# DLRM tower on eight cores: nine instead of seven one-hot tables, 34 instead of 38 gathers, and the ids in the area of the first weights

## Chip, cores and metric

The kernel runs as one program on all 8 cores of a Trainium2 chip. The batch of 2048 rows is split, so each core has 256 rows and all tables and weights of its own. The metric is device microseconds (us) of the slowest core. Names of engines: PE is TensorE, DVE is VectorE, ACT is ScalarE, POOL is GpSimd, SP issues most plain DMAs.

## The reference

```python
e = jnp.stack([tbl_0[ids[:, 0]], ..., tbl_25[ids[:, 25]]], axis=1)      # 2048 x 26 x 128
all_emb = jnp.concatenate([bottom_output[:, None, :], e], axis=1)       # 27 features
gram = jnp.einsum('bfd,bgd->bfg', all_emb, all_emb)
z = gram[:, _TRIU_I, _TRIU_J]                                           # 351 pairs
h = jnp.concatenate([z, r_bottom_output], axis=1)                       # 479 wide
h = jnp.maximum(h @ W_top1 + b_top1, 0.0)                               # 512
h = jnp.maximum(h @ W_top2 + b_top2, 0.0)                               # 256
y = h @ W_top3                                                          # 1
```

All is fp32. Ten of the 26 tables have 1000 rows, the others 1250, 12500 or 125000.

## The kernel before

**Two ways to look up a row.** 19 tables (`GATHERED`) are read by POOL: each indirect DMA of line 294 fetches 128 rows of 512 bytes, and a memset of a spare tile (line 299) stands between two of them as a pause. `GROUPS` has 12 groups: for each tile of 128 batch rows one group of the three tables past `JOINED` = 16 (three gathers), and then blocks of 32, and at the end 16, 8 and 8, batch rows with all 16 joined tables (four, and at the end two, one and one gathers). The gathers are numbered q = 0 to 37 in that order. PE transposes what a group brought ("rows", line 356) and ACT moves it into the tile `XT` (line 623).

The other seven tables (`ONEHOT`, 1000 rows each) are looked up by products. Such a table lies as 128 partitions x 8 rows. PE spreads the ids over all partitions ("spread", line 307), ACT moves them to `ids_rel` (line 588), DVE compares them with k = 0 to 7 ("one-hot", line 493, two tables of a set at once; for set 1 ACT does two of the eight), and PE multiplies table by one-hot ("read", line 337). Table 0 of them is multiplied in fp32; the others are split into two halves in a faster format, the high one by ACT ("split", `make_hi`, line 614), the low one by DVE (`make_lo`, line 499). After a set is read, ACT moves it into `XT` (line 619). `SETS` pairs the seven as sets 0 to 3, the last with one table.

**After the lookups** PE makes the products of 27 x 26 features for four batch rows at once ("gram", line 379; 17 such steps, 0 to 7 for the first tile of 128 rows, 8 to 16 for the second), DVE and ACT each copy half of one (lines 508, 509, 630, 631), and at the end of a tile DVE transposes ("pairs"), both pack ("packs"), PE turns the packed pairs ("turn high", line 402, "turn low", line 409), and the layers follow ("bottom", line 393, and "layer 1", line 418; "layer 2", line 435; "layer 3", line 444).

**The order** is one list, `STEPS`, written by hand. PE, DVE and ACT each walk through the list and do their own part of each step, so nothing on an engine overtakes what stands ahead of it in the list. Engines wait for one another by semaphores. "gram 0" needs all sets of one-hot tables and the first gathered groups of `XT`. SP has a list of its own: ids, index, tables by `LOADS` with misc between, and after a wait for group 2's gathers the weights `w1` and `w2` (lines 274, 275). In what follows "hi4" is the high half of one-hot table 4, "lo4" the low one.

## Time and profile before

| | |
|---|---|
| time, median of 3 runs | 85.17 us (82.62 to 85.32) |
| the profiled execution | 83.22 us |
| its span on the slowest core (core 3) | 81.6 us |
| spans of the 8 cores | 78.6 to 81.6 us |
| busy | PE 66.9, DVE 39.7, ACT 41.0, POOL 56.8 us |
| HBM read | 8.01 MB |

The span is the time from the first to the last instruction of a core; the measured time has 1.6 us more around it. In the page's 40 slices (2.04 us each) POOL is at 8 or 9 tenths up to slice 31 and has nothing after, while PE has slices at 4, at 0 and at 2 in the middle of the run:

```profile
PE   2999999999999949399908977969334999799990
POOL 5189999899999989989988998998998910000000
PEclk9999999999999999999998589999995558999999
DMA  0799999995117898212112112111111110000000
```

A digit is the busy share of the slice in tenths. PEclk is the TensorE clock that was granted: 9 is full (2.4 GHz), 5 is half (1.2 GHz).

### The profile page before, as it was taken

How to read it: one execution, taken by the hardware profiler on the slowest of the kernel's cores; microseconds unless marked ns; L12 is line 12 of the kernel's file. 1: busy time of each engine (PE TensorE's matmuls, PEld its weight loads, DVE VectorE, ACT ScalarE, POOL GpSimd, SP SyncE). 2: the span in 40 equal slices, each digit the busy share in tenths (PEclk: the TensorE clock that was granted, in tenths of full speed). 3: DMA queues.
4: the chain of work that ended last, by engine and by line, in shares of the span. 5: the costliest groups of instructions: out<-in, count | busy, mean ns of one | idle time of the engine just before them, and what ended most of it. 6: DMA issues, size and time to landing. Idle time of an engine off the chain costs nothing.

```text
span 81.6 us, 1301 instructions; the slowest of 8 cores (78.6 to 81.6 us)
## 1 busy us (share of the span) xinstructions
PE 66.9 (82%) x438; PEld 61.3 (75%) x438; DVE 39.7 (49%) x93; ACT 41.0 (50%) x84; POOL 56.8 (70%) x80
## 2 busy tenths in 40 slices
PE   2999999999999949399908977969334999799990
PEld 2977689989999938389908966959224999598980
DVE  0205999999849980045413491031133044584321
ACT  4103988800999481295454493313633547953310
POOL 5189999899999989989988998998998910000000
PEclk9999999999999999999998589999995558999999
DMA  0799999995117898212112112111111110000000
GB/s 0 152 225 221 289 323 301 289 251 175 40 32 104 233 291 261 82 32 62 34 44 64 32 32 60 36 32 54 42 40 48 48 32 0 0 0 0 0 0 1
DMA packets 2536, 8.09 MB, mean 99 GB/s; under 512 B 889, under 2 KB 1018, under 8 KB 2146
## 3 DMA queue, kind: packets, MB, share of 16 engines
q1 hardware_dynamic: 1314, 5.53, 24.5%
q0 software_dynamic: 1216, 2.49, 12.2%
q8 instruction: 3, 0.05, 0.3%
q14 instruction: 3, 0.02, 0.2%
HBM read 8.01 MB, written 0.00 MB: 98 GB/s over the span
## 4 chain that ended last, share of the span: by engine, by line
POOL 60%; PE 18%; issue 9%; DMA 5%; ACT 3%; POOLq 1%; SPq 0%; DVE 0%
POOL rows L294 41%; POOL spare L299 19%; PE ps_gram L379 7%; PE ps_rows L435 4%; DMA rows<-joined,row_index 3%; DMA index<-index_parts 2%; PE ps_rows L356 2%; PE ps_h L418 2%; PE ps_onehot L418 2%; PE ps_gram L444 1%; ACT XT L623 1%; ACT gram L631 1%; ACT gram L630 1%; POOLq L298 1%; PE ps_gram L409 1%
## 5 line engine op out<-in xcount | busy, mean ns | idle before, releaser
L294 POOL DMA_INDIRECT rows<-joined,row_index x32 | 32.2, 1007 | 5.3 <-POOL spare L299 2.8
L379 PE MATMUL ps_gram<-XT 128*128 128x104 f32 x128 | 19.5, 308 | 4.2 <-ACT XT L623 3.9
L379 PEld LDWEIGHTS ps_gram<-XT 128*128 128x128 f32 x128 | 18.2, 222 | 5.2 <-ACT XT L623 4.8
L299 POOL MEMSET spare<- 128x384 f32 x37 | 17.2, 465 | 0.0
L493 DVE TENSOR_SCALAR onehot<-ids_rel 128x512 fp32r<-128x512 f32 (+1 forms) x30 | 15.2, 575 | 3.4 <-ACT ids_rel L588 3.4
L508 DVE COPY gram<-ps_gram 32x104 f32<-32x104 f32 (+1 forms) x17 | 5.3, 314 | 23.3 <-PE ps_gram L379 16.7
L337 PE MATMUL ps_onehot<-onehot,table_hi 128*128 128x256 f32 x48 | 12.1, 292 | 1.0 <-DVE table_lo L499 1.0
L623 ACT COPY XT<-ps_rows 128x512 f32<-128x512 f32 (+3 forms) x12 | 10.6, 883 | 4.5 <-PE ps_rows L356 1.8
L337 PE MATMUL ps_onehot<-onehot,table_lo 128*128 128x256 f32 x48 | 11.6, 282 | 0.0
L356 PE MATMUL ps_rows<-misc,rows 128*128 128x128 f32 x38 | 7.3, 312 | 4.9 <-issue 2.6
L630 ACT COPY gram<-ps_gram 32x104 f32<-32x104 f32 (+1 forms) x17 | 5.4, 317 | 11.0 <-PE ps_gram L379 7.2
L337 PEld LDWEIGHTS ps_onehot<-onehot,table_hi 128*128 128x128 f32 x48 | 9.1, 190 | 1.5 <-DVE table_lo L499 1.4
L356 PEld LDWEIGHTS ps_rows<-misc,rows 128*128 128x128 f32 x38 | 5.2, 164 | 5.5 <-DMA rows<-joined,row_index 2.7
L337 PEld LDWEIGHTS ps_onehot<-onehot,table_lo 128*128 128x128 f32 x48 | 9.2, 191 | 0.0
L315 PE MATMUL ps_rows<-h 128*128 128x128 f32 x36 | 7.2, 383 | 1.5 <-DVE h L478 1.5
L315 PEld LDWEIGHTS ps_rows<-h 128*128 128x128 f32 x36 | 6.8, 290 | 2.1 <-issue 2.1
L499 DVE TENSOR_TENSOR table_lo<-table,table_hi 128x1024 fp32r<-128x1024 f32 x6 | 7.1, 1214 | 1.3 <-ACT table_hi L614 1.3
L294 POOL DMA_INDIRECT rows<-alone,index x6 | 5.8, 974 | 2.7 <-DMA index<-index_parts 1.9
L619 ACT COPY XT<-ps_onehot 128x512 f32<-128x512 f32 (+1 forms) x4 | 3.9, 972 | 7.4 <-PE ps_onehot L337 5.7
L614 ACT CAST table_hi<-table 128x1024 fp32r<-128x1024 f32 x6 | 6.2, 1060 | 0.4 <-DMA table<-small 0.3
L509 DVE COPY gram<-ps_gram 32x104 f32<-32x104 f32 (+1 forms) x17 | 5.4, 320 | 0.2
L631 ACT COPY gram<-ps_gram 32x104 f32<-32x104 f32 (+1 forms) x17 | 5.4, 320 | 0.2
(48 smaller groups left out, 69.5 us busy)
## 6 DMA issues: line engine op xcount, KB each, us to landing
table<-small SPq DMA_DIRECT2D x2, 1024.0 KB
table<-small SPq DMA_DIRECT2D x3, 512.0 KB, 4.7
w_sb<-w SPq DMA_DIRECT2D x1, 1024.0 KB, 7.8
rows<-joined,row_index POOLq DMA_INDIRECT x32, 2.6
w_sb<-w SPq DMA_DIRECT2D x1, 512.0 KB
misc<-misc_in SPq DMA_DIRECT2D x1, 200.5 KB, 7.4
rows<-alone,index POOLq DMA_INDIRECT x6
index<-index_parts SPq DMA_DIRECT2D x1, 38.0 KB, 1.9
```

The source lines that it names most:

```text
L294: nc.gpsimd.indirect_dma_start(rows[:, q, :], None, source, bass.IndirectOffsetOnAxis(ap=row, axis=0)).then_inc(rows_ready[n], 16)
L299: nc.gpsimd.memset(spare[:, :], 0.0).then_inc(pause_over, 1)
L315: nc.tensor.matmul(ps_rows[0][:, 0:TILE], h2[:, 0, 0, :], h2[:, 0, 0, :], start=True, stop=True)
L337: last = nc.tensor.matmul(ps_onehot[p % 2][:, i * B:(i + 1) * B], part[:, k * D:(k + 1) * D], onehot[0:VP, p % RING, k, i, :].bitcast(dt), ...
L356: last = nc.tensor.transpose(ps_rows[n % 2][:, i * 128:(i + 1) * 128], rows[:, gather + i, :], ident[:, :])
L379: last = nc.tensor.matmul(ps_gram[v % 2][:, i * S * GW:(i + 1) * S * GW], four.rearrange("p s f -> p (s f)"), four[:, :, 1:F], start=True, ...
L493: last = nc.vector.tensor_scalar(onehot[0:VP, p % RING, k, 0:size, :], ids_rel[0:VP, SETS[p][0]:SETS[p][-1] + 1, :], float(k), None, ALU.i ...
L499: nc.vector.tensor_tensor(table_lo[0:VP, slot, :], table[0:VP, n, :], table_hi[0:VP, slot, :].bitcast(fp32), ALU.subtract).wait_op(hi_made ...
L614: nc.scalar.copy(table_hi[0:VP, before % SPLIT_RING, :], table[0:VP, n, :]).wait_op(table_ready[LOAD_OF[n]], 16, GE).then_inc(hi_made, 1)
L623: nc.scalar.copy(dst, src).wait_op(rows_full[n % 2], n // 2 + 1, GE).then_inc(rows_moved[n % 2], 1)
L630: nc.scalar.copy(*blocks[0]).wait_op(gram_full, v + 1, GE)
L631: nc.scalar.copy(*blocks[1]).then_inc(gram_moved[v % 2], 1)
```

## The change

Tables 21 and 22, of 1000 rows each, move from the gathered to the one-hot tables. There are now nine one-hot tables in five sets (the last with one table), with two more loads' worth of table (1 MB a core), and 17 gathered ones, of which one stands outside the joined 16. The first group of each tile so has one gather instead of three, and there are 34 gathers; all other groups keep their size. The gathers of the first tile's blocks get numbers lower by two, those of the second tile's blocks numbers lower by four. `STEPS` gets the spread, one-hot, splits and read of the added set. To have room for two more tables, `ids_in` and `ids_f` have no tiles of their own: they lie in `w1_sb`, and the load of `w1` waits until all sets are spread. The fifth spread writes the bank of the first, so it waits until ACT has moved that one.

```diff
-ONEHOT = [6, 7, 8, 9, 10, 12, 16]
+ONEHOT = [6, 7, 8, 9, 10, 12, 16, 21, 22]
...
-LOADS = [[0], [1], [2, 3], [4, 5], [6]]
+LOADS = [[0], [1], [2, 3], [4, 5], [6, 7], [8]]
...
-STEPS = [("spread", 0), ("spread", 1), ("one-hot", 0), ("split", 1), ("spread", 2), ("spread", 3), ("one-hot", 1),
+STEPS = [("spread", 0), ("spread", 1), ("one-hot", 0), ("split", 1), ("spread", 2), ("spread", 3), ("spread", 4), ("one-hot", 1),
          ("warm", 12), ("split", 2), ("split", 3),
          ("read", 0), ("rows", 0), ("place bottom", 0), ("one-hot", 2), ("split", 4), ("split", 5), ("read", 1), ("rows", 1),
-         ("one-hot", 3), ("split", 6), ("read", 2), ("rows", 2), ("read", 3), ("rows", 3),
+         ("one-hot", 3), ("split", 6), ("split", 7), ("read", 2), ("rows", 2), ("one-hot", 4), ("split", 8), ("read", 3), ("rows", 3),
+         ("read", 4),
          ("gram", 0), ("gram", 1), ("gram", 2), ("gram", 3), ("gram", 4), ("rows", 4), ("gram", 5), ("gram", 6), ("gram", 7),
...
-        ids_in = sb("ids_in", [NO + 1, B + NO * 128], i32)
-        ids_f = sb("ids_f", [NO + 1, B])
...
+        w1_flat = w1_sb.rearrange("p c n -> p (c n)")
+        ids_in = w1_flat[0:NO + 1, 0:B + NO * 128].bitcast(i32)
+        ids_f = w1_flat[0:NO + 1, B + NO * 128:B + NO * 128 + B]
...
-        ps_ids = ps_h1[0:2] + ps_gram
+        ps_ids = ps_h1[0:2] + ps_gram + ps_h1[0:1]
...
             sp.wait_ge(rows_ready[2], GROUPS[2][1] * 16)
+            sp.wait_ge(ids_spread, len(SETS))
             sp.dma_start(w1_sb[:, :, :].rearrange("p c n -> p (c n)"), w1).then_inc(w1_ready, 16)
...
                 if p == 0:
                     pe.wait_ge(ids_ready, 16)
+                if p == 4:
+                    pe.wait_ge(ids_rel_made, 1)
```

On DVE, the last part of the one-hot work before the change, from the one-hot of set 2 up to the first gram copy:

```order
L493 TENSOR_SCALAR onehot<-ids_rel 128x512 [waits ids_rel_made]
L493 TENSOR_SCALAR onehot<-ids_rel 128x512 x7
L499 TENSOR_TENSOR table_lo<-table,table_hi 128x1024 [waits hi_made] x2
L493 TENSOR_SCALAR onehot<-ids_rel 128x256 [waits ids_rel_made,table_used]
L493 TENSOR_SCALAR onehot<-ids_rel 128x256 x7
L499 TENSOR_TENSOR table_lo<-table,table_hi 128x1024 [waits hi_made]
L508 COPY gram<-ps_gram 32x4x26 [waits gram_full]
```

The same stretch of DVE after the change:

```order
L499 TENSOR_SCALAR onehot<-ids_rel 128x512 [waits ids_rel_made]
L499 TENSOR_SCALAR onehot<-ids_rel 128x512 x7
L505 TENSOR_TENSOR table_lo<-table,table_hi 128x1024 [waits hi_made] x2
L499 TENSOR_SCALAR onehot<-ids_rel 128x512 [waits ids_rel_made,table_used]
L499 TENSOR_SCALAR onehot<-ids_rel 128x512 x7
L505 TENSOR_TENSOR table_lo<-table,table_hi 128x1024 [waits hi_made] x2
L499 TENSOR_SCALAR onehot<-ids_rel 128x256 [waits ids_rel_made,table_used]
L499 TENSOR_SCALAR onehot<-ids_rel 128x256 x7
L505 TENSOR_TENSOR table_lo<-table,table_hi 128x1024 [waits hi_made]
L514 COPY gram<-ps_gram 32x4x26 [waits gram_full]
```

Set 3 has become 512 wide, and a low half, the one-hot of set 4 and its low half stand between it and the first gram copy.

On PE, the start of the program before the change (the spreads write `ps_h` and `ps_gram`, the warm-up products `ps_rows`):

```order
L307 MATMUL ps_h_0<-ids_f,ids_in 128x256
L307 MATMUL ps_h_1<-ids_f,ids_in 128x256 x2
L307 MATMUL ps_gram<-ids_f,ids_in 128x256 x3
L315 MATMUL ps_rows<-h 128x128 x12
L337 MATMUL ps_onehot<-onehot,table 128x256 [waits onehot_made_vector,table_ready0]
```

And after it (the ids now carry the name of `w_sb`, in which they lie):

```order
L313 MATMUL ps_h_0<-w_sb 128x256
L313 MATMUL ps_h_1<-w_sb 128x256 x2
L313 MATMUL ps_gram<-w_sb 128x256 x4
L313 MATMUL ps_h_0<-w_sb 128x256 [waits ids_rel_made]
L321 MATMUL ps_rows<-h 128x128 x12
L343 MATMUL ps_onehot<-onehot,table 128x256 [waits onehot_made_vector,table_ready0]
```

Two more products (each of them two rows of the trace) stand ahead of the warm-up and of the first table product.

## Rows read from the trace of the kernel before

**Rows 1.** Cores: span in us and mean granted clock of two.

```profile
core 3: 81.6 us, clock 0.937
core 7: 79.3 us, clock 0.978
```

**Rows 2.** The page's chain that ended last, by line.

```profile
POOL rows L294 41%; POOL spare L299 19%; PE ps_gram L379 7%; PE ps_rows L435 4%; DMA rows<-joined,row_index 3%; DMA index<-index_parts 2%; PE ps_rows L356 2%; PE ps_h L418 2%; PE ps_onehot L418 2%; PE ps_gram L444 1%; ACT XT L623 1%; ACT gram L631 1%; ACT gram L630 1%; POOLq L298 1%; PE ps_gram L409 1%
```

**Rows 3.** Timeline of POOL, core 3: start, duration in us; gathers 9, 10, 12, 29, 37.

```profile
19.96 0.95 POOL L294 DMA_INDIRECT rows<-joined,row_index  x1 [0.16 <-POOL spare L299]
...
21.68 0.95 POOL L294 DMA_INDIRECT rows<-joined,row_index  x1 [0.16 <-POOL spare L299]
...
24.78 1.89 POOL L294 DMA_INDIRECT rows<-joined,row_index  x1 [0.16 <-POOL spare L299]
...
52.23 0.95 POOL L294 DMA_INDIRECT rows<-joined,row_index  x1 [0.17 <-issue]
...
64.61 0.95 POOL L294 DMA_INDIRECT rows<-joined,row_index  x1 [0.17 <-issue]
```

**Rows 4.** The chain in order of time, core 3: gather 33 and "rows 8".

```profile
58.42 2.44 DMA rows<-joined,row_index
...
62.45 1.11 PE ps_rows L356 x4
```

**Rows 5.** Timeline of PE, core 3: "gram 0" is released after "rows 3".

```profile
34.06 0.66 PE L356 MATMUL ps_rows<-misc,rows 128*128 128x128 f32 x4 [1.57 <-DMA rows<-joined,row_index]
```

**Rows 6.** Timeline of PE, core 3: first eight spread rows, and "read 0" of table 0.

```profile
4.30 3.78 PE L307 MATMUL ps_h<-ids_f,ids_in 8*128 8x256 f32 x8
...
14.73 3.62 PE L337 MATMUL ps_onehot<-onehot,table 128*128 128x256 f32 x16
```

**Rows 7.** Timeline of ACT, core 3: moves of one-hot sets and rows, hi4 and hi5.

```profile
20.29 1.11 ACT L619 COPY XT<-ps_onehot 128x512 f32<-128x512 f32 x1 [4.21 <-PE ps_onehot L337]
21.17 0.96 ACT L623 COPY XT<-ps_rows 128x384 f32<-128x384 f32 x1
...
22.37 2.02 ACT L614 CAST table_hi<-table 128x1024 fp32r<-128x1024 f32 x2
...
32.52 0.59 ACT L619 COPY XT<-ps_onehot 128x256 f32<-128x256 f32 x1 [1.66 <-issue]
```

**Rows 8.** Groups by form: the move of one gather; busy us, mean ns.

```profile
L623 ACT COPY XT<-ps_rows 128x128 f32<-128x128 f32 x2 | 0.7, 374 | 0.0
```

**Rows 9.** Timeline of DVE, core 3: one-hots of sets 2 and 3, low halves.

```profile
17.87 4.26 DVE L493 TENSOR_SCALAR onehot<-ids_rel 128x512 fp32r<-128x512 f32 x8
23.48 2.36 DVE L499 TENSOR_TENSOR table_lo<-table,table_hi 128x1024 fp32r<-128x1024 f32 x2 [1.34 <-ACT table_hi L614]
25.76 3.37 DVE L493 TENSOR_SCALAR onehot<-ids_rel 128x256 fp32r<-128x256 f32 x8
29.05 1.21 DVE L499 TENSOR_TENSOR table_lo<-table,table_hi 128x1024 fp32r<-128x1024 f32 x1
```

**Rows 10.** Timeline of PE, core 7, from "gram 0" on.

```profile
34.57 5.08 PE L379 MATMUL ps_gram<-XT 128*128 128x104 f32 x40 [0.25 <-ACT XT L619]
...
45.44 0.37 PE L402 MATMUL ps_gram<-misc,packed 128*125 128x128 f32 x1 [0.30 <-ACT packed L640]
48.46 0.66 PE L356 MATMUL ps_rows<-misc,rows 128*128 128x128 f32 x4 [2.65 <-DMA rows<-joined,row_index]
...
51.85 1.04 PE L379 MATMUL ps_gram<-XT 128*128 128x104 f32 x8
...
67.37 0.69 PE L379 MATMUL ps_gram<-XT 128*128 128x104 f32 x4
```

**Rows 11.** Timeline of PE, core 7: "read 0".

```profile
15.85 3.91 PE L337 MATMUL ps_onehot<-onehot,table 128*128 128x256 f32 x16
```

**Rows 12.** Windows, core 3: length, busy by engine, PEclk, DMA share, GB/s.

```profile
2.00:20.00 18.00, 18.00 (x82) 15.59 (x81) 13.39 (x23) 8.11 (x12) 14.66 (x20) 1.00 0.91 250
63.40:66.90 3.50, 3.50 (x18) 3.50 (x18) 0.65 (x2) 1.69 (x3) 2.00 (x3) 0.50 0.16 45
```

## The prediction

> **What bounds the kernel now.** I read first the spans of the cores, then the chain that ended last, and then the timelines of POOL, PE, DVE and ACT. The chain is POOL's: its gathers hold 41% of the span and the pauses between them 19% more [rows 2], and what is left of it is the second tile's tail on PE. In the later part of the run POOL starts a gather every 1.55 us: gathers 29 and 37 are eight apart and start at 52.23 and 64.61 [rows 3], 12.38 / 8. PE follows: gather 33 starts at 58.42, its data take 2.44 us, and PE's transposes of that group ("rows 8") start at 62.45 [rows 4], 4.0 us after the gather's start. So in the second half PE stands and waits for gathers. Also "gram 0", the first step after the lookups, comes out of a gather: the transposes ahead of it had waited 1.57 us for a DMA and start at 34.06 [rows 5]. The one-hot work on DVE ended at 29.05 + 1.21 = 30.26 [rows 9], and the last one-hot set was moved at 32.52 + 0.59 = 33.11 [rows 7]; it had about 1 us to spare. That spare time is what the change spends, and more.
>
> **What the change takes away.** Four gathers with their pauses, 4 x 1.55 = 6.2 us of POOL. The gather that "rows 8" needs is number 29 instead of 33, so it starts at 52.23 and not at 58.42; the last one is number 33.
>
> **What it adds, up to "gram 0".** All on core 3's clock.
> 1. Four more spread rows stand before the warm-up and "read 0". Eight take 3.78 us [rows 6], so 4 x 0.47 = 1.9, and "read 0" starts at 14.73 + 1.9 = 16.6. PE has no gap there that could hide it. The wait for ids_rel_made costs nothing, as ACT moves set 0 before PE is through with sets 1 to 3.
> 2. "read 0" to ACT's move of it: 20.29 - 14.73 = 5.56 [rows 6, 7], so the move is at 22.2.
> 3. ACT is in list order, so hi4 comes after this move, the move of "rows 0" and "place bottom": 22.37 - 20.29 = 2.08 [rows 7]. The rows' move shrinks from three gathers, 0.96, to one, 0.37 [rows 7, 8]: 1.5. hi4 starts at 23.7.
> 4. lo4 starts 23.48 - 22.37 = 1.11 behind hi4 [rows 7, 9]: 24.8. DVE waits for it, before and after. The waiting itself delays all that stands behind on DVE, and this is the whole rest of the one-hot work.
> 5. DVE from there: lo4 and lo5 2.28 (25.76 - 23.48), to 27.1; the one-hot of set 3, now 512 wide like set 2, 4.26, to 31.3; lo6 and lo7 2.28, to 33.6; the one-hot of set 4, 256 wide as set 3 was, 3.29 (29.05 - 25.76), to 36.9; lo8 1.21, to 38.1 [rows 9]. Before, this was 30.26. ACT makes hi6 to hi8 meanwhile, at about 1.0 each (2.02 for two [rows 7]), ahead of need.
> 6. PE reads the last set in the time from the end of lo6 to ACT's move before, 32.52 - 30.26 = 2.26 [rows 7, 9], and the move takes 0.59: 41.0. PE is free for it: "read 3" starts with lo6 at 32.5 and lasts twice the 1.9 of one table, to 36.3, and "rows 3" 0.7 at most [rows 5].
>
> So "gram 0" starts at 41.0 instead of 34.5, 6.5 us later, and by then the gathers for the whole first tile are there.
>
> **From "gram 0" to the end.** PE no longer waits for gathers, so I take its stretches where core 7 did not wait. "gram 0" to "turn high 0": 45.44 - 34.57 = 10.9, to 51.9. "rows 6" is ready and follows after 0.2; from it to "gram 8" 51.85 - 48.46 = 3.4, to 55.5 [rows 10]. "gram 8" to "gram 15" has seven full grams, 12 transposes and 8 rows of "bottom". The 40 gram rows took 5.08 us [rows 10], 0.125 each, so a gram of eight is 1.0, and I give the 20 other rows the same 0.12: 7.0 + 2.4 = 9.4, to 64.9. From "gram 15" to the end of core 7's span: 79.3 - 67.37 = 11.9 [rows 1, 10]. Sum: 76.8.
>
> Is PE then really not waiting? "rows 8" comes at 55.5 + 3 x 1.0 + 1.5 = 60.0 (three grams, four transposes, eight rows of "bottom"). Gather 29 starts at 52.23, and DVE's longer work slows POOL: gathers 9 and 10 are 1.72 apart against 1.55 [rows 3], and 7.8 us more of DVE work meet five gathers, 5 x 0.17 = 0.8. With the 4.0 of [rows 4] it is there at 57.1, a margin of 2.9. The worst case for this price is gather 12, 1.89 instead of 0.95 [rows 3]: 5 x 0.94 = 4.7, there at 60.9, which would cost 1 us. I take the 0.8, as most gathers beside DVE look like it. Here the Trainium skill speaks against the change: "SBUF - State Buffer", section "Who interferes with whom", says that a DVE instruction in a two-port mode holds the port pair that GpSimd needs and blocks it wholly. By that rule gathers would be late by whole DVE instructions; the trace shows steps of 0.17 mostly and one of 0.94, and both ends stay inside the margin or 1 us past it.
>
> 76.8 is a core like core 3 up to "gram 0" that meets no low clock. The time is that of the slowest core, and cores differ: core 7 starts "read 0" at 15.85 [rows 11], 1.1 later than core 3. Before, PE's later wait for gathers swallowed this; now it goes through to the end. 76.8 + 1.1 = 77.9, and with the 1.6 us around the span **79.5 us**. This stands against the profiled run's 83.22 (span 81.6), 4.5% less. The median of the three runs shown is 85.17, 2.3% above that profiled run; I make the sum against the profile, and if the changed kernel's runs lie like these the median reads 81.4, inside the range.
>
> **Edits at nothing.** The load of w1 waits for all spreads, done at about 12.5, while it waits for a gather until past 24 anyway; w1 is first needed by "bottom 0" at about 50. The ids tiles only change place. The ids load is larger by some 20 KB and PE is in its first warm-up then. Tables: in the first 20 us DMA moved 250 GB/s [rows 12]; 1 MB more is 4.2 us, so the tables are in at 24.2, where hi6 is wanted at about 27.8 and hi8 at about 32. If this cover were gone, each us past it would be a us at the end. The w1 load moves behind them, and gathers 12 to 15 may land as late as before, 5 us after their start; "rows 3" is now due only at 36.3.
>
> **Rivals.**
> - *Gathers still set the end.* If the one-hot chain is quicker than summed (the clock rises earlier, the spreads fall to half of 0.47), what stays is the old chain less four gathers: 83.2 - 6.2 = 77.0. Against it speaks that steps 2 to 6 are durations already seen in this trace. Chance 0.1 (77.0 to 78.2).
> - *Low clock in the gram phase.* PE has new waits, about 2 us ahead of "read 3" (30.5 to 32.5) and 1.4 ahead of "read 4". On core 3, PE stood from 59.9 to 62.45 and then worked from 63.4 to 66.9 at a granted clock of 0.50, that is 1.2 instead of 2.4 GHz [rows 12]: 3.5 us for the work of 1.75. Behind "read 3" it falls on a stretch that waits for DVE anyway; behind "gram 0" it counts in full. One such stretch on the slowest core: 81.2; two: 83.0. For it: a mean granted clock of 0.937 on core 3 and 0.978 on core 7 [rows 1] is 10 and 3.5 us at half rate, (1 - 0.937) x 2 x 81.6 and (1 - 0.978) x 2 x 79.3. Against: the long waits for gathers, behind which it fell, go. The Trainium skill, "TensorE: Matmul & The Clock Gate", section "HAM oscillation - how this bites in real kernels", says that a wait for data can put the clock down and the work behind it starts at the low one. The row of 63.4 agrees, and by that rule the new waits would cost about one stretch. Chance 0.28 for one or two.
> - *Slower.* The same mechanism over the whole gram phase: PE stays at 1.2 GHz from "gram 0" on. To be 2% above 83.22 (84.9) 5.4 us must be lost, 10.8 us of PE work at the low clock, three such stretches. From the third on it decides; time 85 to 87. Core 3 has about 10 us of it now, but over its whole span, and PE is denser than before behind "gram 0". Chance 0.06.
> - *No effect.* The gain in gathers is given back wholly because the one-hot chain costs 3 to 4 us more than summed, as when hi6 waits for its table or ACT's list order delays hi6 to hi8: 82 to 84. Chance 0.08.
>
> **How the numbers follow.** The forecast, 78.2 to 80.8, has 0.48. The range from 77.5 to 83.0 takes in the gathers' floor mostly and up to two low stretches, and leaves out the slower rival, half of no effect and the lowest part of the floor. A measurement of this kernel can tell about 2%. Below 81.56 (2% less than 83.22) lie the forecast, the floor and most of the one-stretch case: 0.48 + 0.1 + 0.19 = 0.77. Within 2%: 0.17. Slower: 0.06.
>
> **What the profile would show.** "read 0" at about 16.6 (to 17.7 on the latest core); hi4 at 23.7; DVE ends lo8 at about 38; "gram 0" at 41, released by ACT's move of the last set; PE almost without gather waits after it; the chain that ended last led by DVE and PE instead of POOL; the last gather started by 59.2. Wrong would be: waits of "rows 7" to "rows 11" for DMA (the floor, or slowed gathers), granted clock 0.5 behind 41 us, or DVE waiting for hi6 to hi8.

## The result and the profile after

The changed kernel takes 84.88 us (median of 4 runs, 84.21 to 85.76). The kernel before, run beside it, takes 84.0 (82.62 to 85.32). The ratio is 1.022 with an interval of 1.014 to 1.031: about 2% slower, where the prediction had 79.5 and faster. The profiled execution took 84.99 us with a span of 83.4. Some runs count as disturbed as a whole: the ratios leave these out, the medians do not, no ratio is given where too few others are left, and the profiles of eight, after38, eight_fill, eight_fill_w6, g34_wait, after_again and after_c below are of such runs.

First the cores of the changed kernel, two of the eight (span in us, mean granted clock), to be set beside [rows 1]:

```profile
core 0: 77.3 us, clock 0.978
...
core 3: 83.4 us, clock 0.959
```

Seven cores end at 75.1 to 79.4 us, none of them later than before (78.6 to 79.9), and the core in the middle of the eight 1.3 us sooner (78.1 against 79.4). Core 3 ends at 83.4, 1.8 later than before, and the time is that of the slowest core. The change helps most cores and hurts the one that counts.

The page's slices of core 3 (2.085 us each), and its chain that ended last by engine, to be set beside [rows 2]:

```profile
PE   2999999999999992899979947967499979799991
POOL 5179998999998999998998998998900000000000
PEclk9999999999999999858999999579999999999999
```
```profile
PE 65%; DVE 14%; ACT 8%; issue 6%; another core or an unknown queue 4%; DVEq 0%
```

POOL has left the chain, where it held 60%, and PE has no empty slices any more. So far this is what was forecast. The timeline of PE on core 3 at the places of [rows 5, 6, 10] (start, duration in us; in brackets the idle time ahead and its releaser):

```profile
17.56 3.72 PE L343 MATMUL ps_onehot<-onehot,table 128*128 128x256 f32 x16
...
33.65 0.39 PE L343 MATMUL ps_onehot<-onehot,table_hi 128*128 128x256 f32 x1 [1.83 <-DVE table_lo L505]
...
39.08 0.60 PE L362 MATMUL ps_rows<-misc,rows 128*128 128x128 f32 x4
42.26 5.21 PE L385 MATMUL ps_gram<-XT 128*128 128x104 f32 x40 [0.68 <-issue]
...
61.92 1.04 PE L385 MATMUL ps_gram<-XT 128*128 128x104 f32 x8
...
71.50 0.69 PE L385 MATMUL ps_gram<-XT 128*128 128x104 f32 x4
```

DVE on core 3, the one-hots and low halves of [rows 9]:

```profile
25.92 2.36 DVE L505 TENSOR_TENSOR table_lo<-table,table_hi 128x1024 fp32r<-128x1024 f32 x2 [2.58 <-ACT table_hi L620]
28.20 4.27 DVE L499 TENSOR_SCALAR onehot<-ids_rel 128x512 fp32r<-128x512 f32 x8
32.39 2.35 DVE L505 TENSOR_TENSOR table_lo<-table,table_hi 128x1024 fp32r<-128x1024 f32 x2
34.66 3.36 DVE L499 TENSOR_SCALAR onehot<-ids_rel 128x256 fp32r<-128x256 f32 x8
37.94 1.22 DVE L505 TENSOR_TENSOR table_lo<-table,table_hi 128x1024 fp32r<-128x1024 f32 x1
```

ACT on core 3, the moves and hi4 of [rows 7]:

```profile
23.22 1.10 ACT L625 COPY XT<-ps_onehot 128x512 f32<-128x512 f32 x1 [5.84 <-issue]
...
24.81 2.02 ACT L620 CAST table_hi<-table 128x1024 fp32r<-128x1024 f32 x2
...
41.62 0.59 ACT L625 COPY XT<-ps_onehot 128x256 f32<-128x256 f32 x1 [0.31 <-PE ps_onehot L343]
```

Where the time of core 3 went, "gram" starts on PE:

| stretch, core 3 | before | after | forecast |
|---|---|---|---|
| start to "gram 0" | 34.55 | 42.26 | 41.0 + 1.1 |
| "gram 0" to "gram 8" | 18.48 | 19.66 | 14.5 |
| "gram 8" to "gram 15" | 16.78 | 9.58 | 9.4 |
| "gram 15" to the end | 11.8 | 11.9 | 11.9 |

+7.7, +1.2, -7.2, +0.1: together the 1.8 us. One row of the forecast is wrong, the second, by 5.2 us. On the other cores it is right: core 0 goes from 41.41 to 55.84, 14.4 us:

```profile
41.41 5.08 PE L385 MATMUL ps_gram<-XT 128*128 128x104 f32 x40 [0.68 <-issue]
...
55.84 1.04 PE L385 MATMUL ps_gram<-XT 128*128 128x104 f32 x8
```

**What core 3 does in that stretch.** DVE copies each gram once PE has finished it, and where the row shows that DVE had been waiting, the copy starts when PE is through; so the starts of these copies show PE's real pace. Core 3 after the change, copies of grams 0, 3, 4, 5, 6 and 8:

```profile
43.43 0.33 DVE L514 COPY gram<-ps_gram 32x104 f32<-32x104 f32 x1 [4.28 <-issue]
...
47.13 0.33 DVE L514 COPY gram<-ps_gram 32x104 f32<-32x104 f32 x1 [0.92 <-PE ps_gram L385]
...
48.68 0.32 DVE L514 COPY gram<-ps_gram 32x104 f32<-32x104 f32 x1 [0.88 <-PE ps_gram L385]
...
51.03 0.33 DVE L514 COPY gram<-ps_gram 32x104 f32<-32x104 f32 x1 [1.69 <-remote]
...
53.33 0.32 DVE L514 COPY gram<-ps_gram 32x104 f32<-32x104 f32 x1 [1.63 <-remote]
...
63.00 0.32 DVE L514 COPY gram<-ps_gram 32x104 f32<-32x104 f32 x1 [0.74 <-PE ps_gram L385]
```

Core 0 of the same run, copies of grams 0, 3, 4, 5, 6 and 8:

```profile
42.59 0.33 DVE L514 COPY gram<-ps_gram 32x104 f32<-32x104 f32 x1 [4.29 <-issue]
...
45.45 0.33 DVE L514 COPY gram<-ps_gram 32x104 f32<-32x104 f32 x1 [0.22 <-PE ps_gram L385]
...
46.53 0.33 DVE L514 COPY gram<-ps_gram 32x104 f32<-32x104 f32 x1 [0.41 <-PE ps_gram L385]
...
47.84 0.35 DVE L514 COPY gram<-ps_gram 32x104 f32<-32x104 f32 x1 [0.64 <-PE ps_gram L385]
...
49.51 0.33 DVE L514 COPY gram<-ps_gram 32x104 f32<-32x104 f32 x1 [0.98 <-PE ps_gram L385]
...
56.91 0.32 DVE L514 COPY gram<-ps_gram 32x104 f32<-32x104 f32 x1 [0.74 <-issue]
```

Core 3 is 0.84 behind core 0 at gram 0, 2.15 at gram 4, 3.19 at gram 5, 3.82 at gram 6 and 6.09 at gram 8. It loses 5.25 us, beginning between the copies of grams 2 and 3. And PE's own records run ahead there: the 40 rows of grams 0 to 4 (a product in fp32 stands as two rows) end in them at 42.26 + 5.21 = 47.47, but the copy of gram 4 can start only at 48.68; on core 0 they end at 46.49 and the copy starts at 46.53. The granted clock of core 3 in three windows (length, busy by engine, PEclk, DMA share, GB/s):

```profile
34.80:38.20 3.40, 3.40 (x18) 3.40 (x17) 3.40 (x9) 0.00 (x0) 3.07 (x5) 0.50 0.13 37
...
46.00:52.00 6.00, 4.28 (x32) 3.61 (x31) 2.17 (x7) 3.20 (x8) 5.34 (x9) 0.99 0.13 38
52.00:56.00 4.00, 3.53 (x17) 3.33 (x16) 1.69 (x5) 1.69 (x5) 3.67 (x6) 0.59 0.13 43
```

From 46 to 52 the record says full clock (2.4 GHz) while core 3 falls 2.35 us further behind (3.19 - 0.84 by 51.03). The half clock (1.2 GHz) comes only at about 52.

The trace of before shows the same on core 3, copies of grams 0, 4, 5, 6 and 8:

```profile
35.63 0.32 DVE L508 COPY gram<-ps_gram 32x104 f32<-32x104 f32 x1 [5.37 <-PE ps_gram L379]
...
40.56 0.32 DVE L508 COPY gram<-ps_gram 32x104 f32<-32x104 f32 x1 [0.86 <-PE ps_gram L379]
42.87 0.32 DVE L508 COPY gram<-ps_gram 32x104 f32<-32x104 f32 x1 [1.64 <-remote]
45.16 0.32 DVE L508 COPY gram<-ps_gram 32x104 f32<-32x104 f32 x1 [1.62 <-PE ps_gram L379]
...
56.88 0.32 DVE L508 COPY gram<-ps_gram 32x104 f32<-32x104 f32 x1 [1.94 <-PE ps_gram L379]
```

It was there, but it cost less, since the steps behind it waited for gathers on every core: core 3 ended 2.2 us behind the core in the middle before the change (81.6 against 79.4), and 5.3 after it (83.4 against 78.1). I call it the slow stretch, and its core the slow core. The slow core's loss is, from here on, the time from the copy of gram 0 to that of gram 8 less 14.3 us, what other cores take that wait for nothing (core 0: 56.91 - 42.59). It counts the stretch at the recorded half clock too.

### The profile page after: what moved, and what is told of

Same layout as the page of the kernel before. It is cut to its first block, busy times and chain, and to the rows that moved or that the text cites. A ratio compares the mean times of both kernels' runs of the same rounds, so it can differ in the third digit from the quotient of the medians.

```text
span 83.4 us, 1376 instructions; the slowest of 8 cores (75.1 to 83.4 us)
## 1 busy us (share of the span) xinstructions
PE 72.1 (86%) x470; PEld 66.1 (79%) x470; DVE 46.9 (56%) x103; ACT 43.4 (52%) x88; POOL 52.2 (63%) x72
## 4 chain that ended last, share of the span: by engine, by line
PE 65%; DVE 14%; ACT 8%; issue 6%; another core or an unknown queue 4%; DVEq 0%
PE ps_gram L385 18%; PE ps_onehot L343 13%; PE ps_rows L321 10%; PE ps_h L313 5%; DVE onehot L499 5%; PE ps_rows L441 4%; PE ps_gram L313 4%; DVE table_lo L505 4%; PE ps_h L424 3%; ACT XT L629 3%; PE ps_onehot L424 3%; ACT gram L637 2%; ACT gram L636 2%; DVE pairs L528 1%
## 5 line engine op out<-in xcount | busy, mean ns | idle before, releaser
L499 DVE TENSOR_SCALAR onehot<-ids_rel 128x512 fp32r<-128x512 f32 (+1 forms) x38 | 19.9, 593 | 3.2 <-ACT ids_rel L594 3.2
L385 PEld LDWEIGHTS ps_gram<-XT 128*128 128x128 f32 x128 | 16.2, 199 | 5.2 <-ACT XT L629 3.5
L343 PE MATMUL ps_onehot<-onehot,table_hi 128*128 128x256 f32 x64 | 17.4, 308 | 1.8 <-DVE table_lo L505 1.8
L343 PE MATMUL ps_onehot<-onehot,table_lo 128*128 128x256 f32 x64 | 16.9, 299 | 0.0
L343 PEld LDWEIGHTS ps_onehot<-onehot,table_hi 128*128 128x128 f32 x64 | 13.3, 208 | 2.1 <-DVE table_lo L505 2.1
L343 PEld LDWEIGHTS ps_onehot<-onehot,table_lo 128*128 128x128 f32 x64 | 13.3, 208 | 0.0
L505 DVE TENSOR_TENSOR table_lo<-table,table_hi 128x1024 fp32r<-128x1024 f32 x8 | 9.5, 1217 | 3.2 <-ACT table_hi L620 3.2
L625 ACT COPY XT<-ps_onehot 128x512 f32<-128x512 f32 (+1 forms) x5 | 5.0, 995 | 11.8 <-issue 6.2
L629 ACT COPY XT<-ps_rows 128x512 f32<-128x512 f32 (+2 forms) x12 | 9.8, 815 | 1.5 <-PE ps_rows L362 1.3
L424 PE MATMUL ps_h<-pairs_t,w_sb 128*128 128x128 f32 (+1 forms) x24 | 3.9, 283 | 1.2 <-DVE pairs_t L549 1.2
L313 PE MATMUL ps_h<-w_sb 10*128 10x256 f32 x10 | 4.8, 646 | 0.0
```

Of the source, the lines that this page charges most:

```text
L313: last = nc.tensor.matmul(ps_ids[p][:, i * B:(i + 1) * B], spread_weights[:, n * 128:(n + 1) * 128], ids_f[:, :], start=True, stop=True)
L343: last = nc.tensor.matmul(ps_onehot[p % 2][:, i * B:(i + 1) * B], part[:, k * D:(k + 1) * D], onehot[0:VP, p % RING, k, i, :].bitcast(dt), ...
L385: last = nc.tensor.matmul(ps_gram[v % 2][:, i * S * GW:(i + 1) * S * GW], four.rearrange("p s f -> p (s f)"), four[:, :, 1:F], start=True, ...
L424: product = nc.tensor.matmul(ps_h1[n][:, 0:TILE], w1_sb[0:k, c, n * 128:(n + 1) * 128], pairs_t[0:k, c, :], start=False, stop=(c == 0))
L499: last = nc.vector.tensor_scalar(onehot[0:VP, p % RING, k, 0:size, :], ids_rel[0:VP, SETS[p][0]:SETS[p][-1] + 1, :], float(k), None, ALU.i ...
L505: nc.vector.tensor_tensor(table_lo[0:VP, slot, :], table[0:VP, n, :], table_hi[0:VP, slot, :].bitcast(fp32), ALU.subtract).wait_op(hi_made ...
```

## The experiments

They ran in four groups, each on a chip of its own with the kernel before beside it (medians 82.84, 83.24, 82.98 and 83.25 us).

**Is it the core's data or its number?** The parts of the batch are moved by four cores, in the changed kernel (rot_after) and in the one before (rot_before).

```diff
+        d = (c + 4) % CORES
-        own = {"index_parts": index_parts[c],
...
+        own = {"index_parts": index_parts[d],
...
```

> The changed kernel with the batch parts moved round by four: core c computes the part that core c+4 (mod 8) had, all else the same. It asks where the 4 to 5 us come from that core 3 alone loses between gram 0 and gram 8 (19.7 us there, 14.3 to 15.0 on the others). Theory A, the core itself (its place, its engines): core 3 stays the slowest, span 82.5 to 83.5, gram 0 to gram 8 again 19 us or more, others 75 to 80. Theory B, the data or ids of that batch part: core 7 becomes the slowest with the 19 us, core 3 takes about 14.5 us there and has a span of 77 to 79.

> The same move of the batch parts in the kernel before. Theory A: core 3 is again the one whose DVE copies of gram 4 to gram 7 come late (intervals of 1.6 and 2.3 us where others have 0.9 and 1.3), span some 2 us over the others, about 81.5. Theory B: core 7 has them.

rot_after took 84.6 us, and neither core 3 nor core 7 was the slow one, but core 5:

```profile
core 3: 75.9 us, clock 0.933
...
core 5: 83.0 us, clock 0.959
```

rot_before took 82.92, and there too core 5's copies fall back after gram 3 (37.3, 39.5, 41.8). The next kernel, on the same chip with the batch unmoved, has core 5 as well. On the chips that follow it is core 7, core 1 and core 3. So it is neither the data nor the number: each group of runs has its own slow core, mostly one, and keeps it from kernel to kernel. The repeats agree: the same core is the slowest in all five runs of eight (core 5) and in all four of the changed kernel here (core 3), of after_warm6 (7), after_again (1) and after_c (3), and for the kernel before in 6 of 13, 6 of 7, 9 of 11 and 5 of 7 runs of the four groups. Both expectations missed.

**Does the ids' new place cost anything?** ids_area is the kernel before with seven tables and only the ids laid into the first weights' area.

```diff
-        ids_in = sb("ids_in", [NO + 1, B + NO * 128], i32)
-        ids_f = sb("ids_f", [NO + 1, B])
...
+        ids_in = w1_flat[0:NO + 1, 0:B + NO * 128].bitcast(i32)
+        ids_f = w1_flat[0:NO + 1, B + NO * 128:B + NO * 128 + B]
...
+            sp.wait_ge(ids_spread, len(SETS))
```

> The kernel before with one part of the change alone: ids_in and ids_f lie in the area of w1 and the load of w1 waits for all spreads, the tables stay seven. My theory: no effect, ratio 0.99 to 1.01, since the wait is over 12 us before the load starts. Rival: the place in the memory or the later write costs something, ratio above 1.01; then part of the loss is here.

82.83 us, ratio 0.995 (0.988 to 1.001). It costs nothing.

**One table instead of two.** eight moves only table 21: eight one-hot tables, 36 gathers.

```diff
-ONEHOT = [6, 7, 8, 9, 10, 12, 16, 21, 22]
+ONEHOT = [6, 7, 8, 9, 10, 12, 16, 21]
...
```

> Eight one-hot tables and 36 gathers: the last set becomes full, but there is no fifth set. By the sum of the prediction: one-hot chain longer by 0.9 (one more spread product) + 1.0 (set 3 at 512 instead of 256) + 1.1 (lo7) + 1.9 less overlap, gram 0 at 36.5 to 38 instead of 34.5; gathers end 3.1 us sooner. If core 3 loses its 4 to 5 us in the gram phase whatever stands ahead of it, its end is 36.5..38 + 41 (83.4 - 42.3) = 77.5 to 79, time 79 to 81, ratio 0.95 to 0.98, faster than both kernels. If instead the loss of core 3 comes from the nine tables, eight bring a part of the loss and the ratio is 1.0 to 1.01.

84.6 us (82.97 to 85.11) against 82.84, without a ratio. "gram 0" came at 39.87 on the slow core, not by 38: "read 3" ended just before it and had run at the low clock. The loss there is 5.9 (41.05 to 61.24). No gain shows from half of the move either.

**Gathers alone.** g34 is the kernel before with 34 gathers and its seven one-hot tables; four lookups are left out (their places take the rows of their group's first gather again), so nothing is added to the one-hot chain.

```diff
-                for q in range(gather, gather + size):
+                for q in range(gather, gather + (1 if feature == JOINED else size)):
...
```

> The kernel before with 34 gathers and nothing else: of the three gathers of group 0 and of group 5 only the first is issued, and its rows are transposed three times (so the features of four lookups are wrong; the work of PE, DVE and ACT stays). The other half of the change is left out. Theory 1 (the gathers held the end on every core, and on the one core whose gram phase is slow they hid that): without them the slow core ends at gram 8 (53.0) + 9.6 + 11.9 = 74.5 to 76, the others at about 75 to 76, time 76.5 to 78.5, ratio 0.92 to 0.95. Rival (the gain of fewer gathers is small, as PE cannot use it): ratio above 0.97.

79.52 us (78.96 to 80.83) against 83.24, without a ratio: 3.7 us less, of the 6.2 that four gathers hold on POOL. The slow core (7) ends at 77.4, the others at 72.9 to 75.6. Its first copy is at 35.6 and that of gram 8 at 57.0: loss 7.1, more than in the changed kernel.

**The late "gram 0" alone, with 38 gathers.** after38 is the changed kernel with four idle gathers added, two in each tile's first group.

```diff
-                for q in range(gather, gather + size):
+                extra = [NG + 2 * (n > 0), NG + 2 * (n > 0) + 1] if feature == JOINED else []
+                for q, to in [(q, q) for q in range(gather, gather + size)] + [(gather, to) for to in extra]:
...
```

> The changed kernel with four gathers more, into columns that nobody reads, so 38 as before; the nine one-hot tables stay. Theory 1: the slowest core is PE's from gram 0 on and no longer waits for gathers, which had 3 to 4 us to spare there; its span stays at 83 to 83.5, ratio to before 1.01 to 1.03, the same as the changed kernel; the faster cores (77 to 78.5) now wait for gathers and come to 79 to 81. Rival: gathers still count on the slowest core, then it gets 2 to 6 us longer, ratio 1.05 or more.

87.73 us (86.88 to 88.89), ratio 1.054 (1.040 to 1.067). That gathers would cost nothing behind so late a "gram 0" was a miss. All of the other seven cores now wait for a gather ahead of "rows 8", as core 0:

```profile
63.28 0.66 PE L365 MATMUL ps_rows<-misc,rows 128*128 128x128 f32 x4 [2.26 <-DMA rows<-joined,row_index]
```

The slow core (7) does not: no wait of PE for a gather stands in its rows. Its loss is 5.8, its copy of gram 8 at 62.91, about as in the changed kernel, but from there to the end it needs 24.4 us instead of 20.4:

```profile
65.49 2.04 PE L388 MATMUL ps_gram<-XT 128*128 128x104 f32 x8 [3.04 <-ACT XT L632]
```

A wait of 3.0 us for the move of rows whose last gather had started at 54.3 and landed 2.5 us later, and behind it, from 66 to 74, a granted clock of 0.50: a gram of eight rows takes 2.04 us instead of 1.04. How the four gathers bring this about on the slow core is not shown.

**Is it the time of "gram 0" that counts on the slow core?** after_warm6 halves the warm-up of 12 products ahead of "read 0", which brings the one-hot chain forward.

```diff
-         ("warm", 12), ("split", 2), ("split", 3),
+         ("warm", 6), ("split", 2), ("split", 3),
```

> The changed kernel with 6 instead of 12 warm-up products ahead of read 0 (12 rows of the trace less, 0.22 us each at 1.2 GHz). Theory 1: the one-hot chain from read 0 to gram 0 passes its shift on, so all cores end 1.3 to 2.6 us sooner, ratio to before 0.99 to 1.01 (the changed kernel has 1.02). Rival: the clock rises later for it and read 0 itself runs at 1.2 GHz, then nothing is gained and the ratio stays 1.02.

83.23 us (83.12 to 83.88) against 83.24 for before on that chip. "gram 0" at 38.41 on the slow core, its loss 6.3 (39.6 to 60.2). The 1.4 to 1.5 us by which the changed kernel's median is behind on two other chips are gone, and with this the change is as fast as the kernel before, not faster (no ratio; the changed kernel itself did not run on this chip).

**Does the slow stretch have a fixed length, or does it stretch all work?** gram_twice issues every product of the first tile's grams twice.

```diff
+                    for again in range(2 if v < GRAMS[0] else 1):
...
```

> The changed kernel with every gram product of the first tile issued twice (the second overwrites the first with the same numbers), 32 products more. On an ordinary core gram 0 to gram 8 lasts 14.4 us and becomes 14.4 + 7.1 = 21.5. It asks what the 5 us of the one slow core depend on. Theory P (a stretch of fixed length in which that core's PE works at about half its rate): the slow core is again about 5 us longer, 26 to 27. Theory Q (each gram product costs more on that core, for instance by its access to XT): the loss doubles, 30 to 32. Theory R (late semaphores from PE to DVE and ACT, once per copy): the loss stays or shrinks below 5, as fewer copies per product wait.

90.19 us. Copy of gram 0 to copy of gram 8: 19.4 us on most cores, 24.5 on core 7. Against these cores the loss is 5.1, within the 4.6 to 7.1 of the single products, though PE had 5.1 us more to do: in this one run the stretch ended by itself and didn't slow all of the work. Core 5 lost 2.3 too (21.7).

**With gaps between the grams.** gram_serial lets each gram of the first tile wait until the one before it is copied.

```diff
+                if 0 < v < GRAMS[0]:
+                    pe.wait_ge(gram_moved[(v - 1) % 2], 2 * ((v + 1) // 2))
```

> The changed kernel, but each gram of the first tile waits until the one before it is copied (no overlap of PE and the copies for grams 1 to 7). An ordinary core gets about 7 x 0.8 = 5 to 6 us longer between gram 0 and gram 8 (14.4 to 20). It asks what sets off the slow stretch of the one core. Theory D (dense work of PE in the gram phase sets it off): with gaps after every gram the stretch is gone or much smaller, the slow core is at most 2 us longer than the others. Theory T (a stretch of fixed length that comes about 4 us behind gram 0 whatever the density): half rate hits work that waits half of the time anyway, so its cost is 2 to 4 us. If it is still 5 us or more, the rate is worse than half.

92.8 us. Core 0 ends at 85.3 and core 1 at 90.5 (granted clock 0.880 and 0.868). Core 1 is this chip's slow core, but cores 2, 3, 4 and 6 now end at 89.9 to 90.5 too: with pauses between the grams these cores run long at the low clock, a copy every 2.9 us, and the slow core loses nothing on top (26.6 us from the copy of gram 0 to that of gram 8, the other four 26.4 to 26.7). No way out, but in this one run the slow stretch did not come on top of pauses and the low clock, so it is not a stop of fixed length that comes whatever PE does.

**The changed kernel again**, as it is, on the chip of the last one (after_again).

> The changed kernel as it is, once more beside the kernel before and beside the variants below on one chip, so that the slow core can be compared within a chip. Expected: ratio 1.01 to 1.04; one core of eight 4 to 5 us longer than the others, with gram 0 to gram 8 at 19 to 21 us against 14.4; this core need not have the number it had on the other chips (3, 5 and 7 so far).

84.47 us (82.98 to 84.96) against 82.98, without a ratio; slow core 1 with first copy 43.6 and gram 8's at 62.5, loss 4.6.

**A better version?** eight_fill is eight with 8 products of zeros ahead of "read 3", so that it should not meet the low clock; eight_fill_w6 has the shorter warm-up besides.

```diff
-("read", 2), ("rows", 2), ("read", 3), ("rows", 3),
+("read", 2), ("rows", 2), ("fill", 8), ("read", 3), ("rows", 3),
```

> Eight one-hot tables, and 8 products of zeros on PE between rows 2 and read 3, where PE waits about 2 us for lo6 and then runs read 3 at 1.2 GHz (32 products in 5.4 instead of 3.8 us). With eight tables read 3 is the last set, so this stands on the path. If the wait is what lowers the clock, read 3 takes 3.8 to 4.0 us, gram 0 comes 1.4 to 1.6 us sooner than with eight alone (38.3 against 39.9), and the slow core ends so much sooner: 80.0, ratio to before 0.97 to 1.00. Rival: the clock falls anyway (no gain), ratio as with eight, 1.00 to 1.02.

> The same with 6 instead of 12 warm-up products ahead of read 0, which took 1.5 us or so off the changed kernel. Gram 0 at 36.5 to 37.5; the end of the slow core is gram 0 plus 41.7 as long as no gather is waited for: 78.5 to 79.5, time 80.5, ratio 0.96 to 0.985, faster than both kernels. Rival: gathers (36) set the end then, 1.5 us above that.

84.91 us, ratio 1.018 (1.007 to 1.029), and 84.13, ratio 1.017 (1.010 to 1.024). Both expectations, 80.0 and 80.5, missed. The fill did bring "gram 0" forward (first copy at 39.2 and 37.6 on core 1), and most cores of eight_fill end at 77 us. But core 1 gives it back: its loss up to gram 8 is 5.0 and 7.1, and from PE's row of "gram 8" to the end it takes 28.7 and 28.0 us (54.76 to 83.5, 55.12 to 83.1), where core 3 of the changed kernel took 21.5 (61.92 to 83.4). No wait for a gather stands in those rows; in eight_fill PE is at a granted clock of 0.50 from 62 to 70. In the profiled run of eight_fill cores 2 and 3 also have copies 2 to 3 us apart, and core 3 is even the slowest; in the other five core 3 ends at 76.4 to 80.5 and core 1 is the slowest, so it is not shown that the fill brings this.

**Is the late "gram 0" the whole cause, and does the stretch follow the grams?** The last three ran on one chip. g34_wait is g34 with PE held ahead of "gram 0"; g34_fill is g34 with 64 products of zeros there instead. Both leave out the four lookups that g34 leaves out.

```diff
+                    pe.wait_ge(pause_over, 25)
                     pe.wait_ge(padding_set, 1)
```
```diff
-("read", 3), ("rows", 3),
+("read", 3), ("rows", 3), ("fill", 64),
```

> The kernel before with 34 gathers and nothing added to the one-hot chain (as in g34, four lookups are replaced by repeats of joined rows), but PE is held ahead of gram 0 until POOL's 25th pause is over, at about 42 us, where the changed kernel starts it. Theory 'gram 0 and gathers decide': the 7.5 us later gram 0 is the whole loss, so the slow core ends where the changed kernel's does, 84 to 85 us and 5 us over g34's 79.5, or 1 us more because PE has stood for 8 us and begins gram 0 at the low clock. Theory 'the one-hot work itself slows the slow core' (more table products, more DVE work, more DMA ahead of the grams): 42 + 14.3 + 9.5 + 11.9 + 1.6 = 79.5 to 81 at most.

> As g34_wait, but instead of the hold PE makes 64 products of zeros (128x128, about 0.12 us each at the full clock, 7.8 us) ahead of gram 0, so that it comes to gram 0 at 42 us without a pause and at the full clock. If the slow stretch of the one core is set off by the grams, it still starts some 4 us after gram 0's first copy and costs about 5 us: 84 to 85. If dense work of any kind sets it off, or its place in the run does, part of it falls on the zero products, and gram 0 to gram 8 on the slow core takes 14.3 to 17 us instead of 19.5; the other cores end at about 77.5.

> The changed kernel as it is, on the same chip as the two above, as their yardstick: 84.5, with gram 0's first copy at 43 on the slow core, 19 us from there to gram 8's copy, and 14.5 on the others.

after_c took 84.65 us (82.09 to 85.77) against 83.25, without a ratio, core 3 slow (it ends at 80.5 to 83.1 in the four runs), copies 43.4 and 62.4, loss 4.7. g34_wait took 88.87 (87.31 to 89.75), ratio 1.059 (1.042 to 1.076). Its hold ended later than meant, with "gram 0" at 46.94 and not at 42:

```profile
46.94 7.38 PE L383 MATMUL ps_gram<-XT 128*128 128x104 f32 x40 [15.06 <-POOL spare L300]
```

So its first copy is at 49.0, 5.6 us behind after_c's, and its slow core ends at 88.2, 5.2 behind after_c's 83.0. They take 39.2 and 39.6 us from there to the end. With the one-hot work of before and a late "gram 0" the time is near that of the changed kernel, moved along with "gram 0". That the two agree so closely is in part luck: behind the hold of 15 us PE ran its first grams at the half clock (7.38 us for the 40 rows instead of 5.21), and the slow core lost only 2.9 more than core 1 (49.0 to 67.7 against 49.0 to 64.8); in two of the four runs it ended 0.2 and 0.6 behind the next core. That the added one-hot work has no hand in the slow stretch rests rather on g34 and on the kernel before, which have the stretch without that work.

g34_fill took 92.7 (92.02 to 93.64). The zeros took twice what I had given them: each such fp32 product stands as two rows, 128 in all. Core 3 and then core 1:

```profile
31.53 14.65 PE L322 MATMUL ps_h<-h 128*128 128x128 f32 x128
```
```profile
33.73 14.46 PE L322 MATMUL ps_h<-h 128*128 128x128 f32 x128
```

By these records core 3 begins 2.2 us sooner than core 1 and keeps its pace. The copies of gram 0, core 3 and core 1:

```profile
52.59 0.32 DVE L518 COPY gram<-ps_gram 32x104 f32<-32x104 f32 x1 [24.28 <-remote]
```
```profile
49.09 0.32 DVE L518 COPY gram<-ps_gram 32x104 f32<-32x104 f32 x1 [17.88 <-issue]
```

From the start of the zeros to the first copy core 3 needs 21.1 us and core 1 15.4: it lost 5.7 us in the zeros, while the record shows full clock and no gap from 31.5 to 46. After that it lost 2.6 more up to gram 8 (17.4 against core 1's 14.8). So the slow stretch does not belong to the grams, nor to the numbers that PE multiplies.

But not all dense work brings it. On core 3 of the changed kernel PE is busy without a gap from 17.6 to 31.8 at a granted clock of 1.00, from 21 on mostly with products in the faster format of the split tables, and ACT's moves of sets 1 and 2 start 0.04 and 0.03 us after PE's records have these sets end (27.12 and 31.39):

```profile
27.16 1.14 ACT L625 COPY XT<-ps_onehot 128x512 f32<-128x512 f32 x1 [0.32 <-PE ps_onehot L343]
...
31.42 1.05 ACT L625 COPY XT<-ps_onehot 128x512 f32<-128x512 f32 x1 [0.34 <-issue]
```

Nothing is lost there. Grams and zeros are fp32 products. Whether it is this format, the place in the run or something else that sets the stretch off, no run separates.

## Why the prediction was wrong

**Right: the reading of what bounds the kernel, and the gathers.** POOL set the end before. Four gathers less, with nothing added, gave 3.7 us (g34), and the same four cost about 3 us when put back (after38, 87.73 against 83.24, less the 1.4 us that the changed kernel itself lost on two other chips), though on the slow core not by a wait for a gather. DVE's longer work slowed the gathers about as taken: gather 29 starts at 53.38 on core 3, 1.15 behind 52.23, where 0.8 was taken and 4.7 was the worst case.

**Right: the chain up to "gram 0", steps 1 to 6.** Core 3 began "read 0" at 17.56, 0.96 after the 16.6 of step 1 and inside the 17.7 that the prediction gave for the latest core. From there each step holds to 0.3 us: move of set 0 at 23.22 (22.2), hi4 24.81 (23.7), lo4 25.92 (24.8), one-hot of set 3 28.20 (27.1), lo6 32.39 (31.3), one-hot of set 4 34.66 (33.6), lo8 37.94 (36.9), last move 41.62 (40.4). "gram 0" came at 42.26, where 41.0 + 1.1 = 42.1 was said. The start 1 us later is thus what the prediction had put on top for differing cores, and not a second loss. Which core starts late is no matter of its number: core 7, taken there as the late one, now began "read 0" at 14.23.

**One size off in step 6, without harm.** "read 3" was given 3.8 us; it took from 33.65 to 39.08, where "rows 3" begins, at granted clock 0.50 from 34.8 to 38.2, behind a wait of 1.83. The prediction had this rival and said that it falls where PE waits for DVE anyway. It does: PE was through only about when lo8 was (39.16). The Trainium skill, "TensorE: Matmul & The Clock Gate", section "HAM oscillation - how this bites in real kernels", says that a wait for data can put the clock down, so that the work behind it starts at the low one. The rows agree in part: "read 3" ran its first 1.1 us at the full clock and fell to the low one at about 34.8.

**Wrong: "From 'gram 0' to the end. PE no longer waits for gathers, so I take its stretches where core 7 did not wait."** "gram 0" to "gram 8" was sized from core 7 at 14.5 us. The slowest core took 19.66. With 19.66 in place of 14.5 the prediction's own sum gives 79.5 + 5.2 = 84.7; the run had 84.99. The term for the difference between cores (1.1, their start) was right and was not the one that mattered: the slow core differs in this stretch. The trace of before held it: core 3 took 18.48 us there, with copies 2.3 us apart (40.56, 42.87, 45.16), and the prediction, which took core 7's rows for this stretch, has no word on them; it counted core 3's low clock over the whole span and let it go with the waits for gathers.

**Which rival it was.** None as written. "Slower" had the right place, the gram phase, and the wrong size: it wanted three stretches of granted half clock behind "gram 0" and gave that 0.06. There was one, of 3.4 us (about 52 to 55.3), worth 1.7. The other 3.5 of the 5.2 us fell where the record shows full clock. Neither the new waits of PE nor hi6 to hi8, the tables, w1 or the ids' place had a part in it; and after "gram 0" no wait of PE on core 3 was put down to a gather. The largest of its waits (total, times, longest) is for ACT's moves of the transposed rows, up to 1.5 us at a time:

```profile
PE ps_gram L385 <- ACT XT L629: 2.7, 4, 1.5
```

**Where the expected gain went.** Two by two, medians less that of before on the same chip:

| | "gram 0" early (34.5) | "gram 0" late (42) |
|---|---|---|
| 38 gathers | 0 (before) | +4.5 (after38) |
| 34 gathers | -3.7 (g34) | +1.4 to +1.5 (after_c, after_again) |

The gathers give 3 to 4 us and the later "gram 0" costs 4.5 to 5.2. These are differences across three chips and without ratios but for after38, so they are rough. In the kernel before every core waited for gathers behind its first tile, so that the slow stretch cost the slow core less: in rot_before it took 21.4 us from the copy of gram 0 to that of gram 8, and the others 18.5 to 20.2. The change takes the slack away and, with "gram 0" 7.7 us later, puts the slow stretch on the path of the core that sets the time. On the other seven cores the same exchange gains 0 to 4.2 us, 1.3 in the middle: they end about 78.1, close to the prediction's 76.8 to 77.9.

**What stays open** is what the slow stretch is. Shown is that it sits mostly on one core in each of the five groups; that it comes in dense fp32 products, grams or zeros, and not in the dense reads of the split tables; and that PE's records and the granted clock don't show its first part. In one run pauses took it away at the price of the low clock. Nearest at hand is that the core's clock falls earlier than the record says. The pace does not quite fit: in g34_wait, at a granted clock of 0.50, copies come 1.7 us apart (core 1: 48.97, 50.68, 52.38), in the slow stretch mostly 1.55 to 1.6, on the other cores 0.9 to 1.1. So this stays a guess.
## What to carry to other kernels

Where the time is that of the slowest core, size every stretch from that core's own rows, and explain an excess over the others before dropping it: core 3 took 11.1 us for the copies of grams 0 to 7 before the change (35.63 to 46.71), core 7 in the same trace 7.8 (35.75 to 43.56), and no wait of PE for a gather stands in those 3.3 us. Work that is taken from a bounding engine is worth only as much as the next path is shorter, and this one was moved later by 7.7 us to save 6.2. To read PE's real pace, take the starts of the copies that wait for its products rather than PE's records.

## What I had not expected of the hardware

- In each of five groups of runs mostly one core falls back by 4.6 to 7.1 us in dense fp32 products on PE: core 3, 5, 7, 1 and 3. Neither moving the data nor changing the kernel moved it off its core.
- Its loss was larger the earlier the grams came: on one chip first copy at 35.6, loss 7.1; at 39.6, 6.3; at 42.8, 5.8; on another at 37.6, 7.1; at 39.2, 5.0; at 43.6, 4.6.
- PE's records there ran ahead of what the engines behind PE could take: by 1.2 us at gram 4 after the change, and by 5 us or more in g34_fill, where the record has gram 0's first products at 46.0 and the copy starts at 52.59.
- The granted clock does not show a slow pace at the start either: on core 3 after the change the 24 rows of the warm-up ahead of "read 0" take 5.49 us, 0.229 each, at a granted clock of 1.00, and 128 rows of the same product in g34_fill take 14.65, 0.114 each.
- In the profiled run of eight_fill two further cores had slow stretches.
